# Four-layer GNN on one Trainium2 core: VectorE reads one operand from PSUM, layer 1 sums unscaled rows, background jobs on a new timetable

### Which function is being tuned?

```python
# layer 1 (K = 10), e = w(row, col)
out = h = x
for _ in range(10):
    out = segment_sum(out[col] * w, row) * 0.9 + h * 0.1
out = out / theta
# layer 2 (K = 16), with self-loops
h = x
for _ in range(16):
    h = 0.9 * segment_sum(norm * h[row], col) + 0.1 * x
# layer 3: two of these, each with a PReLU
h = prelu(segment_sum((h @ W)[src] * norm, dst) + b)
x = layernorm(x + layer(x))   # after every layer
```

### What does the change do?

In layer 2 the sum of a group (`sum_up`) is written to its PSUM bank instead of to T, and the scaling (`pass_on`) reads it from there. In layer 1 the running total (`update`) adds the unscaled sum straight from the bank, directly after `pass_on`, and is scaled once at the end; the banks are handed back one step later accordingly. The background jobs keep their negative half in PSUM, and their first rectify and merge come one slot earlier. The jobs get a new timetable: in layer 1 the periods are 6 slots in pass 0, 4 in passes 1 to 7 and 8 in pass 8 (81 jobs), 19 jobs run beside the gather of own rows at the start of layer 2, and the 49 "slots" jobs follow from the first pass of layer 2. The lots of output rows are cut anew, and one is now also sent ahead of pass 1 of layer 2.

```diff
-NODE_PERIOD, SLOT_PERIOD = 4, 6
 SLOTS = 40
+NODE_PERIODS = (6,) + (4,) * 7 + (8,)
+OWN_SLOTS, OWN_PERIOD, SLOT_PERIOD = 80, 4, 6
 OWN = 25
 AHEAD_GROUPS = 2
...
-LOTS = (2, 3) * 7 + (4, 3, 4, 3)
-LOT_SENT = {"smooth": tuple((p, 0) for p in range(2, 16)) + ((15, 49),) * 2, "conv1": ((0, 49),) * 2}
-LOT_LOADED = {"smooth": tuple((p, 42) for p in range(1, 15)) + ((15, 12), (15, 24)), "conv1": ((0, 8), (0, 20))}
+LOTS = (2,) * 10 + (3,) * 5 + (3, 4, 3, 4)
+LOT_SENT = {"smooth": tuple((p, 0) for p in range(1, 16)) + ((15, 49),) * 2, "conv1": ((0, 49),) * 2}
...
-        first_slot = (len(nodes) - 1) * NODE_PERIOD + SLOT_PERIOD
-        self.begin = [n * NODE_PERIOD for n in range(len(nodes))] + [first_slot + n * SLOT_PERIOD for n in range(NGP)]
+        layer1 = (K1 - 1) * SLOTS
+        begin = [p * SLOTS + n for p, period in enumerate(NODE_PERIODS) for n in range(0, SLOTS - period + 1, period)]
+        begin += [layer1 + n * OWN_PERIOD for n in range(len(nodes) - len(begin))]
+        self.begin = begin + [layer1 + OWN_SLOTS + n * SLOT_PERIOD for n in range(NGP)]
         self.at_slot = {slot: n for n, slot in enumerate(self.begin)}
+        turned = sorted({slot + offset - layer1 for slot in self.begin for offset in (2, 4, 7, 10)})
...
         n = due(8)
         if kind == "act" and n is not None:
             self.rectify_second(eng, n)
...
         n = due(9)
         if kind == "dve" and n is not None:
             self.merge_second(eng, n)
-        n = due(6)
...
         if n:
-            pe.wait_ge(self.rect1, n)
+            pe.wait_ge(self.merged1, n)
...
     def merge_first(self, dve, n):
         w = U * self.parts(n)
...
+        up, z = self.up[self.copy(n)][:, 0:w], self.p.bank[5][0:D, 0:w]
+        self.nc.vector.scalar_tensor_tensor(out=up, in0=z, scalar=self.p.neg[:, 0:1], in1=up, op0=ALU.mult, op1=ALU.add
+                                            ).then_inc(self.merged1, 1)
 
...
 
     def merge_second(self, dve, n):
...
-        self.link(dve, v.scalar_tensor_tensor(out=up, in0=self.down[self.copy(n)][:, 0:w], scalar=self.p.neg[:, 0:1], in1=up,
-                                              op0=ALU.mult, op1=ALU.add))
...
+        v.tensor_tensor(out=up, in0=z, in1=self.xt[n % 2][:, 0:w], op=ALU.add).then_inc(self.merged2, 1)
 
...
             def background(kind, eng, p, g):
 
                 if tails and 1 <= g <= SLOTS and p < final:
-                    tails.turn(kind, eng, (p + (K1 - 1) * smooth) * SLOTS + g - 1)
+                    return tails.turn(kind, eng, p * SLOTS + g - 1 + ((K1 - 1) * SLOTS + OWN_SLOTS) * smooth)
+
+            def between(kind, eng, slot):
+
+                return tails.turn(kind, eng, (K1 - 1) * SLOTS + slot)
...
                         pe.wait_ge(split, q + 1)
                     if q >= RB:
-                        pe.wait_ge(summed.sem, summed.at + q - RB + 1)
+                        if q - RB < updates:
+                            pe.wait_ge(made.sem, made.at + q - RB + 1)
+                        else:
...
-                            pe.wait_ge(made.sem, made.at + q - RB + 1)
+                            pe.wait_ge(ready.sem, ready.at + q - RB + 1)
                         else:
                             pe.wait_ge(summed.sem, summed.at + q - RB + 1)
...
                 if conv:
                     pe.wait_ge(zones, 2)
+                if smooth:
+                    for slot in range(OWN_SLOTS):
+                        last = between("pe", pe, slot)
+                        if slot in self.tails.own_steps:
+                            last.then_inc(stepped.sem, 1)
                 for p in range(K):
                     for g in range(steps_of):
...
                         link(v.scalar_tensor_tensor(out=there, in0=group(XS, g), scalar=10.0, in1=there, op0=ALU.mult,
                                                     op1=ALU.add))
-                    v.tensor_tensor(out=there, in0=b, in1=there, op=ALU.add).then_inc(summed.sem, 1)
+                    v.tensor_tensor(out=there if p == final else b, in0=b, in1=there, op=ALU.add).then_inc(summed.sem, 1)
 
                 def pass_on(p, g):
 
                     q = p * NGP + g
                     at = slice(g * U, (g + 1) * U)
+                    b = b_bank(q)[:, 0:GD]
                     if power:
-                        o = O[q % RO][:, :].rearrange("p (u d) -> p u d", d=D)
                         if back_at(g) == NGP:
                             step_back(dve, q)
                         free(dve, q)
-                        if q >= RO:
-                            dve.wait_ge(ready.sem, ready.at + q - RO + 1)
-                        of, by = b_bank(q)[:, 0:GD].rearrange("p (u d) -> p u d", d=D), self.lcoef if p == final else self.coef_s
+                        o, by = b if p == final else O[q % RO][:, :], self.lcoef if p == final else self.coef_s
                     else:
                         dve.wait_ge(summed.sem, summed.at + q + 1)
-                        o = of = group(T, g).rearrange("p (u d) -> p u d", d=D)
-                        by = self.coef_d
-                    v.tensor_tensor(out=o, in0=of, in1=by[:, at].unsqueeze(2).to_broadcast([P, U, D]), op=ALU.mult
-                                    ).then_inc(made.sem, 1)
+                        o, by = group(T, g), self.coef_d
+                    v.tensor_tensor(out=by_row(o), in0=by_row(b), in1=by[:, at].unsqueeze(2).to_broadcast([P, U, D]),
+                                    op=ALU.mult).then_inc(made.sem, 1)
 
                 def update(p, g):
 
                     q = p * NGP + g
-                    there, o = group(T, g), O[q % RO][:, :]
-                    dve.wait_ge(made.sem, made.at + q + 1)
+                    there, b = group(T, g), b_bank(q)[:, 0:GD]
                     if p == 0:
-                        v.tensor_copy(there, o).then_inc(ready.sem, 1)
-                    else:
-                        dve.wait_ge(ready.sem, ready.at + q - NGP + 1)
-                        if p != final - 1:
-                            v.tensor_tensor(out=there, in0=there, in1=o, op=ALU.add).then_inc(ready.sem, 1)
-                            return
-                        if g == 0:
-                            for r in range(RO):
-                                dve.wait_ge(own_landed[r], own_count(r, own_chunk(NT - 1) + 1))
-                        by = self.icoef[:, g * U:(g + 1) * U].unsqueeze(2).to_broadcast([P, U, D])
-                        cube = there.rearrange("p (u d) -> p u d", d=D)
-                        link(v.tensor_tensor(out=there, in0=there, in1=o, op=ALU.add))
-                        link(v.tensor_tensor(out=cube, in0=cube, in1=by, op=ALU.mult))
-                        link(v.scalar_tensor_tensor(out=there, in0=group(XS, g), scalar=KAP, in1=there, op0=ALU.mult,
-                                                    op1=ALU.add))
-                        dve.sem_inc(ready.sem, 1)
+                        v.tensor_copy(there, b).then_inc(ready.sem, 1)
+                        return
+                    dve.wait_ge(ready.sem, ready.at + q - NGP + 1)
+                    if p == final:
+                        dve.wait_ge(made.sem, made.at + q + 1)
+                    if p != final - 1:
+                        v.tensor_tensor(out=there, in0=b, in1=there, op=ALU.add).then_inc(ready.sem, 1)
+                        return
+                    if g == 0:
+                        for r in range(RO):
+                            dve.wait_ge(own_landed[r], own_count(r, own_chunk(NT - 1) + 1))
+                    by = self.lcoef[:, g * U:(g + 1) * U].unsqueeze(2).to_broadcast([P, U, D])
+                    link(v.tensor_tensor(out=b, in0=b, in1=there, op=ALU.add))
+                    link(v.scalar_tensor_tensor(out=by_row(there), in0=by_row(b), scalar=0.1, in1=by, op0=ALU.mult,
+                                                op1=ALU.mult))
+                    v.scalar_tensor_tensor(out=there, in0=group(XS, g), scalar=KAP, in1=there, op0=ALU.mult, op1=ALU.add
+                                           ).then_inc(ready.sem, 1)
 
                 def spread(g):
 
@@ -2139,6 +2174,9 @@
                         v.memset(x[D:D + 1, :], 1.0).then_inc(zones, 1)
                 if smooth:
                     for g in range(NGP):
+                        for slot in range(OWN_SLOTS):
+                            if slot * (NGP - 5) // OWN_SLOTS == g:
+                                between("dve", dve, slot)
                         dve.wait_ge(self.fills(g), self.full(g))
                         own_rows = group(T, g).rearrange("p (u d) -> p u d", d=D)
                         by_root, by_dinv = (x[:, g * U:(g + 1) * U].unsqueeze(2).to_broadcast([P, U, D])
@@ -2155,13 +2193,10 @@
                                 if smooth:
                                     sum_up(p, n)
                                 pass_on(p, n)
-                            for n in updated(g):
```

(84 more changed lines are left out.)

5 lines of the change are left out of this document (1 added, 4 removed).

### Where does the old version spend its time?

How to read it: one execution, slowest core, us unless ns; L and a number is a source line. 1 busy time by engine, 2 the same in 40 slices (tenths; PEclk the granted TensorE clock), 3 DMA queues, 4 the chain that set the end, 5 groups by cost and what they waited for, 6 DMA issues and landing times. The chain is left out here.

```text
span 9380.8 us, 85944 instructions
## 1 busy us (share of the span) xinstructions
PE 5571.1 (59%) x23638; PEld 4454.3 (47%) x23638; DVE 4873.3 (52%) x12137; ACT 1985.4 (21%) x5391; POOL 6899.3 (74%) x7074
## 2 busy tenths in 40 slices
PE   7575644444444444304777877777677776765643
PEld 6565633333333333203665666556555655555643
DVE  7686545444544456633555555555444444455454
ACT  2354531111111111422211111111000000046433
POOL 7676677777777776667677777777777777777777
PEclk9776655555555555556777777777765666666555
DMA  7663534333433333423344444444333333333311
GB/s 145 132 182 101 94 98 105 100 99 99 109 99 101 100 99 89 112 68 75 94 110 109 113 113 107 109 107 109 96 95 94 98 95 93 96 96 87 89 46 38
DMA packets 896288, 938.67 MB, mean 100 GB/s; under 512 B 370431, under 2 KB 786305, under 8 KB 895711
## 3 DMA queue, kind: packets, MB, share of 16 engines
q1 hardware_dynamic: 652838, 588.49, 20.9%
q0 software_dynamic: 225792, 323.35, 18.1%
q10 hardware_dynamic: 17178, 21.33, 0.7%
HBM read 561.02 MB, written 399.34 MB: 102 GB/s over the span
## 5 line engine op out<-in xcount | busy, mean ns | idle before, releaser
L1830 POOL DMA_INDIRECT l_g<-tab,l x2940 | 2844.8, 968 | 933.5 <-issue 877.5
L2014 DVE TENSOR_TENSOR_SCAN l_w<-l_m,l_w,bank 96x512 f32<-96x512 bf16 x1248 | 1592.0, 1276 | 2965.2 <-PE bank L1857 2962.9
L1857 PE MATMUL bank<-ident,l_g 128*96 128x128 f32 x5096 | 1211.5, 384 | 1967.6 <-DMA l_g<-tab,l 964.8
L1830 POOL DMA_INDIRECT l_g<-tab,XM x1764 | 1772.5, 1005 | 602.3 <-issue 523.7
L1857 PEld LDWEIGHTS bank<-ident,l_g 128*96 128x96 f32 x5096 | 807.0, 177 | 2427.0 <-DMA l_g<-tab,l 1090.1
L1874 PEld LDWEIGHTS bank<-ident,l_w 96*128 96x128 f32 x6272 | 1606.4, 328 | 353.4 <-issue 290.4
L1874 PE MATMUL bank<-ident,l_w 96*128 96x96 f32 x6272 | 1512.3, 405 | 9.4 <-DVE l_w L2014 9.2
L1865 PE MATMUL bank<-XM,ident 128*128 128x384 f32 x1568 | 959.1, 707 | 0.0
L373 ACT ACTIVATE tail_sc<-tail_mv,eps_x 125x4 f32<-125x4 f32 (+1 forms) x149 | 44.3, 297 | 2294.6 <-DVE tail_mean L365 2294.6
L393 ACT ACTIVATE tail_y<-bank,tail_of,tail_sc 125x96 f32<-125x96 f32 (+1 forms) x596 | 208.7, 431 | 1300.4 <-DVE tail_of L384 1300.4
L285 PE MATMUL bank<-tail_xt,v 96*96 96x500 f32 (+1 forms) x298 | 279.0, 1038 | 323.2 <-ACT tail_xt L280 323.2
(11 more groups left out here) (318 smaller groups left out, 9607.8 us busy)
## 6 DMA issues: line engine op xcount, KB each, us to landing
tab<-T SPq DMA_DIRECT2D x784, 192.0 KB, 2.4
tab<-l_o SPq DMA_DIRECT2D x441, 192.0 KB, 2.9
l_m<-mask_d SPq DMA_DIRECT2D x784, 96.0 KB, 2.7
l_m<-mask_s SPq DMA_DIRECT2D x490, 96.0 KB, 2.7
l_g<-tab,l POOLq DMA_INDIRECT x2940
l_g<-tab,XM POOLq DMA_INDIRECT x1764
x3t<-XM SPq DMA_DIRECT2D x98, 192.0 KB
x_meta<-in_x_dram SPq DMA_DIRECT2D x25, 750.0 KB
```

Source lines behind the costliest of these rows:

```text
L1830: nc.gpsimd.indirect_dma_start(out=tile(G[q % RG], t), out_offset=None, in_=tables[0:table_at + (2 - p % 2) * TR, :] if p else first, in_o ...
L1857: last = nc.tensor.transpose(a_bank(q)[0:D, u:GE:U], G[q % RG][:, u * D:(u + 1) * D], self.ident[:, :])
L2014: v.tensor_tensor_scan(out=W[q % RW][:, :], data0=masks[q % RM][:, :], data1=a_bank(q)[0:D, :], initial=W[(q - 1) % RW][:, GE - 1:GE] if q ...
```

### How fast was the old version?

| what | value |
| --- | --- |
| median of 3 runs | 9375.67 us (9374.41 to 9386.8) |
| the profiled execution: time, span | 9382.56 us, 9380.8 us |
| GpSimd (POOL) busy | 6899.3 us, 74% |
| TensorE matmul busy | 5571.1 us, 59% |
| VectorE busy | 4873.3 us, 52% |
| ScalarE busy | 1985.4 us, 21% |
| DMA queues, share of the 16 engines' span | q1 20.9%, q0 (indirect) 18.1% |

### What was predicted before the run?

The prediction took GpSimd's gathers to set the time in both repeated layers. From 9376 us it took 146 for shorter gathers and 10 for the store wait, and added about 5: 9225 us, range 9185 to 9280 us.

### What happened to the run time?

The kernel now needs 3.0% less time.

| | before | after |
| --- | --- | --- |
| median of 4 runs | 9375.04 us | 9094.29 us (9087.82 to 9103.47) |
| span of the profiled execution | 9380.8 us | 9085.7 us |
| GpSimd busy | 6899.3 us | 6722.8 us |
| VectorE busy | 4873.3 us | 4883.0 us |
| ScalarE busy | 1985.4 us | 1989.2 us |

The ratio is 0.9701, with a 95% interval of 0.9685 to 0.9718: 281 us less. The two profiled executions lie 295 us apart, 14 us more than the medians, so what is added up from their rows comes to 295 us. VectorE does as much as before; the gain is GpSimd's.

The account below looks back on a forecast made before the run.

Parts of the forecast that it names:

- The excess over 944 ns: Gathers of both repeated layers: 61 ns x 1764 = 108 us and 24 ns x 2940 = 70 us above the median.
- 32 us of the excess kept back: Excess expected to stay: 20 us for weighing, own-row split and layer 1's last two passes, 12 us for its last pass.
- The two groups of gathers that were counted: The 1764 gathers of layer 1 and 2940 of layer 2, forecast to gain 178 - 32 = 146 us.
- the wait for the table's stores: GpSimd's wait ahead of a pass, 28 us over three places; filling layer 2's pass 1 with eight sends gains 10 us.
- VectorE has slack: Both repeated layers: VectorE's own work gets no shorter to speak of, and it has slack; no time counted.
- The 19 jobs beside the own rows: Start of layer 2: jobs at 14 us each finish within about 280 us plus seven groups of lead; cost 0 to 15 us.

### Why the prediction of 9225 us was too high

The measured time is 9094.29 us, 281 us below the kernel before, where 150 were forecast and the range ended at 9185 us. The main cause is as forecast: gathers on GpSimd, which set the pace of both repeated layers, no longer wait for VectorE operations whose operands both lie in SBUF. Layer 2's mean fell from 968 to 944 ns and layer 1's from 1005 to 948 ns. By the profiled executions, which lie 295 us apart, shorter gathers brought 179 us of it. With the operand changes alone (the earlier job steps that go with them included) the kernel took 9175.35 us, 201.5 us less than before. In layer 2 this is shown by runs that changed one operand and nothing else, below. In layer 1 the operands were changed only together with the unscaled total and the earlier job steps: with the earlier steps alone its gathers averaged 984 ns, with all of these 950 ns. What was missed is the second cause, the waits of GpSimd behind the background jobs: 92 us by the profiles, put at nothing in the forecast.

- **The excess over 944 ns goes with the VectorE operations that have both operands in SBUF.** Right. With one such operation per group put back in layer 2 the kernel took 59.5 us more and its gathers went from 944 to 964 ns. One more operation per group cost 44.0 us more with both operands in SBUF than with one in PSUM (gathers at 959 and 945 ns). The Trainium skill says the same in "SBUF — State Buffer", section "Who interferes with whom": a VectorE instruction with two SBUF inputs contends with a GpSimd instruction that reads SBUF, and one with at most one, outside the 2-port perf modes, does not. The trace agrees: in layer 2 before, gathers that began 0.1 to 0.3 us into such an operation were stretched, all 91 of them, by 0.13 to 0.34 us in the mean; after, none of 98 that began inside the same operation with a PSUM operand lasted over 0.96 us. The same section of the Trainium skill also tells of a probe in which `tensor_tensor` did not stall DMAs. The operation here is a `tensor_tensor` and the gathers are DMAs that GpSimd issues, and they were stretched; the measurement decides. In layer 1 before, the stretched gathers also lie beside operations with two SBUF operands, but some 39 of 91 us of the stretch in passes 1 to 7 fell on gathers that began before the operation did.
- **32 us of the excess kept back.** Too careful. For weighing, own-row split and layer 1's last two passes 20 us were kept, 12 us for the last pass as not paced by GpSimd. Left were 4 ns x 1764 = 7 us in layer 1 and 6 us more on the own-row gathers. The last pass of layer 1 fell from 252.5 to 244.4 us; its gathers ran back to back both times, so GpSimd paced it after all. The two groups of gathers that were counted gained 168 us, not 146, and the gathers of the two passes 0, which the sum left out, 10 us more.
- **Beside the stretch only the wait for the table's stores, 28 us over three places, was counted, of which 10 us would go.** This is the step that failed. It read one line of GpSimd's waits and passed over its neighbours: 83.6 us of waits for TensorE, and the long gap ahead of layer 1's pass 9 that the profile files under "issue". In the whole change the idle time fell by 116 us. Of that, 92 us had been put at nothing: 15 in pass 0 of layer 1, 52 in layer 1's later passes and the gaps between them, 24 in pass 0 of layer 2. The store wait itself was under-sized too: 25.2 of its 28.3 us stood in the one place that the change fills, ahead of layer 2's pass 1, and it fell to 3.6 us, so it gave 25 us and not 10. With the timetable and the lots alone the kernel took 9272.57 us, 104.3 us less, with gathers at 967 and 1000 ns instead of 968 and 1005.
- **VectorE has slack.** True as a share and wrong as a reason. Where a job comes every four groups, VectorE, TensorE and ScalarE hand on to each other in turn. Pass 8 of layer 1 needed 27.7 us per job, the two passes 0 24 to 27 us, against 20 to 21 us of gathers. These passes have extra work in that chain: three linked updates in pass 8, ScalarE's scaling of each gathered group in the passes 0. The new timetable thins the jobs in just these passes. Moving the first rectify and merge one slot earlier in the kernel before took the time per job in pass 8 to 24.4 us, and the kernel to 9306.64 us, 66.5 us less.
- **The 19 jobs beside the own rows would cost 0 to 15 us.** Right: the own-row gathers took 253.8 instead of 247.7 us, and pass 0 began straight behind them, 0.3 us later, in both kernels.

The parts overlap. Operands with the earlier steps 201.5 us and timetable with the lots 104.3 us sum to 306 us, and the change brought 281: the waits inside pass 8 of layer 1 vanish by either. How much of the 201.5 us is operands and how much the earlier steps cannot be fully split, since a negative half kept in the bank forces the earlier merge: TensorE's next transposes need that bank. The 66.5 us of the earlier steps alone also hold 37 us of shorter gathers in layer 1, which the operands would have brought anyway. What the lots alone brought is not shown by a run of its own.

### What carries over to other kernels?

When GpSimd's indirect DMAs set the pace, compare their mean with their median: where VectorE operations with both operands in SBUF lie under the long ones, (mean - median) x count is to be had, and here one PSUM operand recovered nearly all of it. Before you sum up a gain for the pacing engine, read every line of its idle time, and the single long gaps under "issue" too. A background job costs a serial hand-over between engines and not its busy time, so thin the jobs where the pass's own chain is longest, and put the steps of one engine into the same slot. Then look at every pass: that last move took 30 us off pass 8 of layer 1 and added 11 us to pass 0 of layer 2.

### What did the runs show of the hardware?

- In layer 2 a gather waits only when it begins inside the VectorE operation, and until about 0.1 us before that one's end. A scaling that began 0.1 to 0.9 us after the gather left it at 0.94 us, and was itself no slower on the whole (562 ns from SBUF, 558 ns from PSUM; of the 262 from SBUF that were looked at, none over 0.63 us). The Trainium skill, in "SBUF — State Buffer", section "SBUF: two separate sides", has whoever comes first hold the port pair for its whole instruction; the gather was held up so, and no VectorE operation was held up for a whole gather of 0.94 us, so for that side the measurement decides. That the gather needs the port only near its start would fit layer 2, not the pattern in the next point, and was not tested.
- Layer 1 before has a second pattern, which stays open: of 138 gathers that began 0.8 to 1.0 us before the recorded start of the total (T and l_o, both in SBUF, queued straight behind the operation that writes l_o), 135 were stretched, by 0.28 us in the mean. With the job steps one slot earlier and nothing else changed, gathers before the total had 14 us of stretch in passes 1 to 7 instead of 39. With the total read from the bank, in the kernel after, none of 81 at the same distance was.
- A VectorE operation with two inputs of 128x384 takes the same with the one in either memory (558 and 560 ns for the added one), and writing its result to PSUM instead of SBUF costs 8 ns (the sum of a group in layer 2's middle passes, 529 and 537 ns).
- The same shift of job steps helped one pass and hurt another. With the steps one slot earlier and the operands and timetable of before, layer 2's pass 0 took 283.4 instead of 272.8 us, and GpSimd's idle time in it rose from 83.9 to 95.0 us. With the operands changed too it took 285.6 us, with 100.7 us idle. So most of the rise is the steps' and not that of shorter gathers; why is open.
